# An attention and expert block on one core: score banks dealt anew, one fetch moved to SyncE, one key split put behind the maxima

### Which function is being tuned?

```python
# x: (4, 512, 128) f32, 16 heads of 8 features, 8 experts
mod = (silu(c) @ wmod).reshape(4, 6, 1, 128)
sa, ca, ga, sb, cb, gb = (mod[:, i] for i in range(6))   # ga, gb: size held at 0.25 or more
h = layernorm(x) * (1 + ca) + sa
q, k, v = (h @ Wq.T, h @ Wk.T, h @ Wv.T)                 # split into heads
scores = q @ k^T / sqrt(8) - slope[head] * |i - j|       # -inf where j > i
x = x + ga * (softmax(scores) @ v) @ Wo.T
h = layernorm(x) * (1 + cb) + sb
chosen = argmax(h @ gate_w.T)                            # one expert per token
x = x + gb * (h + h @ expert_w[chosen].T)
```

### What does the change do?

The first-pass scores have two banks and the transposed ones three; the lists of banks that depend on them follow. SyncE issues both halves of the fetches of batch 1 (b == 1), and ScalarE those of batches 2 and 3 alone. GpSimd's split of the keys of batch 1 waits until the maxima of the second couple of pairs have been split.

```diff
-    AB, BB = 3, 2
+    AB, BB = 2, 3
...
-        HEADS_BANKS, ATTN_BANKS, OUT_BANKS = [side, b_bank[0]], [a_bank[0], a_bank[1]], [a_bank[2], b_bank[1]]
+        HEADS_BANKS, ATTN_BANKS, OUT_BANKS = [side, b_bank[0]], [a_bank[0], a_bank[1]], [b_bank[2], b_bank[1]]
         PLACE_BANKS = b_bank + [v_bank, e_bank]
...
                 sp.dma_start(*fetched(b, s, st, 0, 0, PAIRS)).then_inc(stacked[b % 2], 16)
+                if b == 1:
+
+                    sp.dma_start(*fetched(b, s, st, 1, 0, PAIRS)).then_inc(stacked[b % 2], 16)
...
                 pool.wait_ge(side_by_act, by_act("key" if s else "query", b))
+                if b == 1 and s == 1:
+
+                    pool.wait_ge(maxima_split, 2)
...
-                if g >= 0 and g // 8 + 1 < B and (g % 8, k) in FETCH:
+                if g >= PAIRS and g // 8 + 1 < B and (g % 8, k) in FETCH:
                     b, s = g // 8 + 1, FETCH[g % 8, k]
-                    if b >= 2:
-
-                        act.wait_ge(b_filled, 3 * PAIRS * 2 * (b - 1))
+
+                    act.wait_ge(b_filled, 3 * PAIRS * 2 * (b - 1))
 
                     act.wait_ge(parts_stored[s], 16 * len(RUNS) * (b + 1))
```

### What did one profiled run look like?

One profiled execution on the slowest core, in us unless ns is written; L12 is line 12 of the kernel. 1 busy time (PEld: TensorE's weight loads), 2 busy tenths in 40 slices (PEclk: granted clock), 3 DMA queues, 4 the chain that ended last, 5 costly groups with the idle time before them and its releaser, 6 DMA issues.

```text
span 223.6 us, 6425 instructions
## 1 busy us (share of the span) xinstructions
PE 187.3 (84%) x2207; PEld 118.5 (53%) x2210; DVE 167.0 (75%) x715; ACT 140.1 (63%) x305; POOL 117.9 (53%) x205
## 2 busy tenths in 40 slices
PE   7979996639779887689788999898799989879993
PEld 2525443215345344356435867564477756449892
DVE  2878889646997899989979689699977874203685
ACT  5449364426787794598977455787765649865200
POOL 7241085555387879356249954342686462379100
PEclk9999995785999999999999999999999999999998
DMA  5997678945000158500503765005000000420011
GB/s 143 180 357 192 161 106 224 162 132 138 0 4 3 51 152 222 135 16 4 186 9 142 130 164 138 0 4 211 35 0 4 3 4 3 130 110 0 14 35 47
DMA packets 16943, 20.99 MB, mean 94 GB/s; under 512 B 1912, under 2 KB 13968, under 8 KB 16400
## 3 DMA queue, kind: packets, MB, share of 16 engines
q1 hardware_dynamic: 14368, 18.22, 30.5%
q10 hardware_dynamic: 2544, 2.36, 4.9%
HBM read 13.08 MB, written 7.36 MB: 91 GB/s over the span
## 4 chain that ended last, share of the span: by engine, by line
PE 51%; ACT 19%; issue 9%; DVE 9%; DMA 7%; SPq 3%; ACTq 0%; DVEq 0%
ACT probs L1009 12%; PE v_bank L779 10%; PE e_bank L622 10%; PE b_bank L740 8%; DMA parts_scratch<-parts 6%; PE a_bank L730 4%; DVE scored L1222 4%; PE side L660 2%; PE side L604 2%; SPq L476 2%; PE side L663 2%; ACT normed L991 2%; PE e_bank L609 1%; DMA x_sb<-x 1%; PE a_bank L921 1%
## 5 line engine op out<-in xcount | busy, mean ns | idle before, releaser
L1222 DVE CUSTOM_DVE_ANT_0 scored<-a_bank,causal_sb 128x512 bf16<-128x512 f32 (+3 forms) x256 | 110.9, 486 | 26.3 <-PE a_bank L730 25.7
L1009 ACT ACTIVATE probs<-b_bank 128x512 f32<-128x512 f32 x178 | 84.4, 523 | 41.8 <-PE b_bank L740 34.8
L740 PE MATMUL b_bank<-q_stack,k_stack 63*128 63x128 bf16 (+2 forms) x414 | 56.1, 250 | 23.8 <-ACT probs L1009 12.2
L559 POOL TENSOR_SCALAR_AFFINE_SELECT probs<-probs 128x512 f32<-128x512 f32 x64 | 39.7, 646 | 49.0 <-ACT probs L1009 49.0
L730 PE MATMUL a_bank<-k_stack,q_stack 54*128 54x512 bf16 (+3 forms) x256 | 59.1, 313 | 1.0 <-ACT k_stack L1028 0.8
L740 PEld LDWEIGHTS b_bank<-q_stack,k_stack 63*128 63x128 bf16 (+1 forms) x414 | 25.7, 96 | 50.2 <-ACT probs L1009 30.7
L779 PE MATMUL v_bank<-probs,v_aug 128*32 128x128 f32 (+2 forms) x896 | 44.9, 327 | 1.7 <-ACT probs L1009 1.7
L779 PEld LDWEIGHTS v_bank<-probs,v_aug 128*32 128x32 f32 x896 | 23.4, 110 | 18.0 <-issue 10.2
L622 PE MATMUL e_bank<-ew_gated,masked 128*128 128x128 f32 x192 | 25.2, 281 | 0.0
L622 PEld LDWEIGHTS e_bank<-ew_gated,masked 128*128 128x128 f32 x192 | 22.7, 191 | 1.8 <-issue 1.0
L581 POOL TENSOR_TENSOR masked<-h2T,chosen 128x512 f32<-128x512 f32 x20 | 22.7, 1163 | 0.0
(11 more groups left out here) (183 smaller groups left out, 248.2 us busy)
## 6 DMA issues: line engine op xcount, KB each, us to landing
parts_scratch<-parts SPq DMA_DIRECT2D x8, 384.0 KB, 4.1
chosen<-onehot_scratch SPq DMA_DIRECT2D x3, 1024.0 KB, 4.7
parts_scratch<-parts SPq DMA_DIRECT2D x8, 256.0 KB, 3.8
q_stack<-parts_scratch ACTq DMA_DIRECT2D x3, 384.0 KB, 5.2
q_stack<-parts_scratch SPq DMA_DIRECT2D x3, 384.0 KB, 5.6
k_stack<-parts_scratch SPq DMA_DIRECT2D x3, 384.0 KB, 5.0
k_stack<-parts_scratch ACTq DMA_DIRECT2D x3, 384.0 KB, 5.5
parts_scratch<-parts SPq DMA_DIRECT2D x8, 128.0 KB, 4.2
```

Source lines behind the costliest of these rows:

```text
L559: nc.gpsimd.affine_select(out=diag, in_=diag, compare_op=ALU.is_ge, fill=0.0, base=0, pattern=[[0, TT], [1, 128]], channel_multiplier=-1)\
L740: return nc.tensor.matmul(bank_of_b(6 * g + 2 * k + h)[:, at:at + cols], k_stack[b % 2][lo:hi, k0:k0 + 128], q_stack[b % 2][lo:hi, q0:q0 + ...
L1009: nc.scalar.activation(probs[:, u % 2, 2 * (g % 2) + par, P_AT[k]:P_AT[k] + WIDTH[k]], bank_of_b(n)[:, 0:WIDTH[k]], ACT.Exp).then_inc(b_em ...
L1222: last = nc.vector.tensor_tensor_reduce(out=scored[:, n % 4, at:at + keys], in0=a_bank[n % AB][:, at:at + keys], in1=causal_sb[:, T - keys:T],
```

### What were the times without the change?

| what | us |
|---|---|
| measured time, median of 3 | 227.67 |
| the profiled execution, its time and its span | 225.68, 223.6 |
| busy: PE, DVE, ACT, POOL | 187.3, 167.0, 140.1, 117.9 |
| DVE busy in 80 to 94 and in 150 to 164 us | 13.20, 13.41 |
| PE's wait on DVE's maxima that ends at 35.23 us | 1.94 |
| key parts of batch 1: last group of issues begins, stored | 39.92, 49.06 |
| key fetch of batch 1: one issue on SyncE, on ScalarE's queue | 0.33, 0.36 |
| key fetch, issue to landing: SyncE, ScalarE's queue | 4.9, 5.5 |
| first scores of pair 8 (batch 1) | 57.43 |
| granted clock in 35 to 52 us and in 66 to 178 us | 0.70, 1.00 |

### Faster or slower?

New time over old: 1.0443, so slower.

The changed kernel takes 236.72 us (median of 4, 235.16 to 238.34), the kernel before in the same comparison 227.82 us: ratio 1.0443, 95% interval 1.0387 to 1.05. It is slower, outside the range that was given. The ratio is not the quotient of the two medians, which is 1.039. Runs more than 1.5% above the fastest of their kernel are left out of a ratio but not of the medians, which leaves 3 of 10 runs with the banks put back. The profiled execution has a span of 233.7 us, 10.1 us more than before.

The account below looks back on a forecast made before the run. Behind two TensorE stalls, TensorE, VectorE and ScalarE were taken to share the limit. From 227.67 us, 3.5 us gained at the stalls and 1 us lost by the exchange of banks gave 225.2 us, range 221.5 to 229.5 us.

Parts of the forecast that it names:

- The exchange of banks: Whole loop: about 5 us of TensorE's waits on exponentials saved, about 6 us on maxima added; net 1 us lost.
- The slower ending: First four pairs: two banks starve VectorE, waits on maxima grow 9 us, keys arrive no sooner; about 230 us; slower 0.21.
- The key split behind the maxima: TensorE's 1.9 us wait at 35 us: splitting the maxima without GpSimd beside it gives back about 1.8 us.
- The fetch on SyncE: ScalarE's 3.9 us standstill behind the second batch's key store ends, and with it TensorE's 3.1 us wait on exponentials.
- The second step that failed: Second batch's start: 3.5 us of the 4.9 us from key split and fetch arrives; no later stage takes it back.

### Why was the prediction wrong?

The forecast was 225.2 us, faster; the changed kernel took 236.72 us against 227.82 us.

**The exchange of banks was mis-sized; it is the main cause.** It was put at a net loss of 1 us: about 5 us of waits on exponentials saved, about 6 us of waits on maxima added. It cost 7 to 8 us: with the exchange alone the kernel took 235.06 us against 226.66 us (ratio 1.0317, 1.0254 to 1.0379), and with the banks put back and the rest of the change kept it was not slower (227.26 us; 0.9939, 0.9867 to 1.0011). From 54 us to near the end of the loop, where the forecast had counted, waits on exponentials fell from 7.7 to 4.4 us, and waits on maxima rose from 4.5 us in 10 waits to 13.9 us in 34. Nor was the saving a gain in time: with two banks for each kind and the spare one left idle, the waits on exponentials are 7.6 us over the whole execution, against 4.8 us in the changed kernel, and those on maxima 13.0 against 16.1 us, and that kernel took 236.44 us.

TensorE starts both kinds of scores together, so the later of two gates decides. Before, in the last batch of the loop, this was mostly ScalarE (2.6 us against 0.6 us); with two first-pass banks it is VectorE (4.9 us against 0.9 us), and more often, 12 times against 2. The batch, at a granted clock of 1.00 throughout, takes 2.7 us longer (44.79 against 42.10 us): TensorE's idle time is 2.1 us more and its busy time 0.6 us. With the exchange alone the four batches, in order, lose 2.1, 2.8, 3.5 and 2.7 us; together the 11.0 us between the spans of 223.6 and 234.6 us. Adding to the 10 waits that were there missed that a lost buffer makes new waits where there had been none.

Not all of the loss shows as waiting. Over the whole profiled execution TensorE's idle time fell from 36.3 to 34.8 us, while its busy time rose from 187.3 to 198.9 us, at a mean granted clock of 0.934 in place of 0.967. The forecast had no term for the clock. It is not the main cause: with one more idle matmul (one whose result is not used) per free step in the first pairs of the changed kernel the mean clock was 0.963, and the span was still 231.2 us. How the loss divides between waits and clock was not measured.

**The slower ending was named; its direction came, its place did not.** Two banks would starve VectorE in the first four pairs, the waits on maxima would grow by 9 us, and the time would be about 230 us. From 54 us on they grew by 9.4 us, but the three later batches lost 9.0 of the 11.0 us with the exchange alone. The chance given to a slower kernel, 0.21, and the size were too small.

**The key split behind the maxima: right in its place, without a gain shown in the time.** Splitting the second couple of maxima (those of two pairs of heads) was to fall from 2.19 to 0.36 us. In the changed kernel the first of the two instructions took 0.18 us, where with the old order (exchange of banks alone) it took 1.00 us. Its effect on the time was not measured apart from that of the moved fetch. The Trainium skill, in "SBUF — State Buffer", section "Who interferes with whom", says that a VectorE instruction that needs the port pair it shares with GpSimd blocks fully while GpSimd holds it for an instruction. The trace of before agrees: GpSimd's instruction ran to 32.19 + 1.15 = 33.34 us and VectorE's, begun at 32.26 us, to 33.37 us.

**The fetch on SyncE: right for ScalarE, wrong for the end.** ScalarE no longer stood still for the 3.9 us behind the key store, and with the banks put back the split of the fourth couple of maxima, the last of the first batch, began at 48.95 us in place of 57.38 us, more than the 4.9 us counted. The key store landed at 48.18 us, 0.9 us sooner, as forecast; in the changed kernel itself the fetch was issued only at 50.35 us, 1.3 us later than before. The second step that failed is that 3.5 us of it would last and no later stage would take it back. With the banks put back the pause came from SyncE: rows of maxima that were ready at 44.2 us were issued behind the wait for the store and behind both fetches and landed at 55.46 us, so the next batch began at 55.50 us, 1.9 us ahead of before and not 3.5 us. TensorE, which had waited 6.5 us for them, then worked at 1.2 GHz, a granted clock of 0.50, to about 65 us, and by the end of the second batch the lead was gone (98.34 against 97.68 us). With two banks for each kind it was the same: the first batch ended ahead, at 53.18 us, and TensorE then waited 3.7 us for such rows. Whether the rows would have landed sooner ahead of the fetches was not tried. The Trainium skill, in "DMA: Bandwidth & Descriptors", section "Issuing engines are not separate DMA queues", says that transfers started by different engines end on the same 16 DMA engines, and that a second issuer saves only issue time. The traces agree: the key fetch took 4.9 and 5.5 us to landing from two issuers before, and a median of 5.4 us from SyncE alone with the banks put back.

### What carries over to other kernels?

Where one engine feeds two consumers in lockstep, as here, the bank belongs to the consumer whose delay comes last once the other's is removed, and total waits per releaser did not tell that: compare one stretch at full clock with the bank taken away and given to nobody. A wait that goes away can be the shadow of a new one elsewhere. When a wait is moved off a busy engine to a queue that works in order, look at what already stands behind it in that queue.

### What did the runs show of the hardware?

Three waits of TensorE on maxima, 0.25, 0.36 and 0.24 us between 18 and 22 us, came in the changed kernel before the granted clock fell at about 22.6 us; it was 0.50 from 23 to 29 us, though TensorE was busy 5.91 of those 6 us. With one more idle matmul per free step before and between such waits the clock stayed at 1.00. And four transfers of 2 KB each, issued behind two fetches of 384 KB on the same queue, landed at 55.46 us, over 6 us after the first of them was issued.
